# A two-layer conditioned residual kernel: the summing of x chunks, the clip, the load queue, the orders, the stores and the Newton step changed together

### What does this kernel compute?

```python
dg, db = cond @ down_gamma, cond @ down_beta          # (64, 64) each
ug, ub = cond @ up_gamma, cond @ up_beta              # (64, 256) each
w_down = down_project[None] * dg[:, None] + db[:, None]
act    = relu(einsum('bsd,bdh->bsh', x, w_down))
w_up   = up_project[None] * ug[:, None] + ub[:, None]
x      = x + (einsum('bsh,bhd->bsd', act, w_up) + x)
styles = cond @ (affine_w / sqrt(128)).T + affine_b
dcoefs = rsqrt(sum((weight[None] * styles[:, None])**2, axis=2) + 1e-8)
y      = einsum('blc,oc->blo', x * styles[:, None], weight) * dcoefs[:, None]
x      = x + clip(y + bias, -256, 256)
```

### What does the change do?

- **Chunk sum on GpSimd.** A new operation `pair_x` on GpSimd adds the two channel chunks of `hT` (128x512 elements) into `x_pair`, in two buffers. `down` is split into `down_project` (4 matmuls, as g = 0 before) and `down_sum`: ones times `x_pair`, 2 matmuls where there were 4. `down_sum` waits for `x_paired`.
- **Clip by relu.** ScalarE's `demodulate` uses Relu with a bias raised by 128, which gives the lower clip at once; `finish` takes the minimum with 256; the last copy scales by 2 and subtracts 256. `cap` of half 0 is gone. For tiles 0 and 2 ScalarE does half 1 as well; for tiles 1 and 3 to 6 VectorE keeps multiply and `clip_low`.
- **One load queue.** `up_project` and `affine_w` go to SyncE behind tile 1, the two vectors to ScalarE's queue; no load waits for anything any more.
- **x0 in four blocks**, each with its semaphore. The first transposes go block by block.
- **Tiles 5 and 6 stored in halves** (`HALVED = 5`), tile 7 in four parts of 128 KB.
- `off_sc` has two buffers; `offset_scale(4)` moves to VectorE, reading `ps_sum` directly, and `evacuate_sum(4)` goes. Tile 7's three GpSimd operations are done in two token halves each.
- **Newton step**: reciprocal and three more operations in place of four more.
- `WARM` is 8, on the ones (64x64), which wait for less than the identity.
- New orders on all engines.

```diff
-            for half in range(2):
-                blocks = slice(half * TJ // 2, (half + 1) * TJ // 2)
-                sp.dma_start(x_nat[:, 0, blocks], x_tiles[0][:, blocks]).then_inc(x_half[half], 16)
+            for j in range(TJ):
+                sp.dma_start(x_nat[:, 0, j], x_tiles[0][:, j]).then_inc(x_block[j], 16)
...
-            sp.wait_ge(x_half[0], 16)
+            for part in range(2):
+                sp.dma_start(up_sb[part * H:(part + 1) * H, :], up_project).then_inc(up_in, 16)
+            sp.dma_start(aff_sb[:], affine_w.rearrange("(c p) w -> p c w", p=P)).then_inc(aff_in, 16)
...
             for n in range(2, TILES):
-                sp.wait_ge(xT_ps, n - 1)
                 sp.dma_start(x_nat[:, n], x_tiles[n]).then_inc(x_loaded[n], 16)
...
+            def store(n):
+                parts = 1 if n < HALVED else 2
+                for part in range(parts):
+                    blocks = slice(part * TJ // parts, (part + 1) * TJ // parts)
+                    sp.wait_ge(out_ready, outs_before(n) + part + 1)
+                    sp.dma_start(out_tiles[n][:, blocks], out_nat[:, n, blocks]).then_inc(out_stored, 16)
...
+            def demodulate(t, c):
+                act.wait_ge(y_ps[c], t + 1)
                 for b in range(TB):
...
+                    last = act.activation(tokens, tokens, ACT.Relu, bias=vec_cols[:, DC + c:DC + c + 1],
+                                          scale=demod[:, c, t * TB + b:t * TB + b + 1])
+                last.then_inc(y_clipped[c], 1)
...
+            def offset_scale(t):
+                dve.wait_ge(up_ps, t + 1)
+                wait(dve, x2_ready, t - 1)
+                sums = by_batch(ps_sum[:].unsqueeze(1).to_broadcast([P, DC, T]))
+                dve.tensor_tensor(by_batch(off_sc[:, t % 2]), sums, per_batch(up_tab[:, 1, :, batches(t)]),
+                                  ALU.mult).then_inc(dve_off_scaled, 1)
...
+            def pair_x(t):
+                pool.wait_ge(xT_sb, t + 1)
+                if t == 0:
+                    pool.wait_ge(first_xT_sb, 1)
+                wait(pool, down_ps, t - 1)
+                pool.tensor_tensor(x_pair[:, t % 2], hT[:, t, 0], hT[:, t, 1], ALU.add).then_inc(x_paired, 1)
...
+            def down_sum(t):
+
+                pe.wait_ge(x_paired, t + 1)
+                for half in range(2):
+                    last = pe.matmul(down_bank(t)[half * H:(half + 1) * H, 1], ones[:], x_pair[:, t % 2, halves(half)],
+                                     start=True, stop=True)
                 last.then_inc(down_ps, 1)
```

More of the change, by code:

```diff
@@ L32, in bass_cond_resid @@
     CAP = CLAMP / 2
-    WARM = 5
+    WARM = 8
     LAST = TILES - 1
+    HALVED = 5
+    DEMOD_ON_DVE = (1, 3, 4, 5, 6)
+    OFFSET_ON_DVE = (4,)
     assert H == P // 2 and C == P and DC == 2 and TILES == 8
@@ L131, in wait, with sums_before, outs_before @@
                 eng.wait_ge(s, count)
+        def sums_before(t):
+            return sum(n not in OFFSET_ON_DVE for n in range(t))
+        def outs_before(t):
+            return t + max(0, t - HALVED)
         def batches(t):
@@ L195, in _ @@
+            store(0)
+            store(1)
+            store(2)
+            store(3)
+            store(4)
+            store(5)
+            end_store(0, 0)
+            store(6)
+            end_store(0, 1)
+            end_store(1, 0)
+            end_store(1, 1)
+            sp.wait_ge(out_stored, 16 * (outs_before(LAST) + 2 * DC))
         @block.scalar
@@ L473, in _ @@
             scale_up(3)
+            relu_low(4)
+            dve.wait_ge(newton, 4)
             demodulate(1)
-            relu_low(4)
+            clip_low(1)
             add_up(3)
-            cap(1, 1, False)
-            cap(1, 0, True)
+            finish(1, 1)
             scale_down(5)
@@ L573, in _ @@
             offset_add(1)
+            modulate(1)
             offset_scale(2)
-            modulate(1)
+            pair_x(5)
             offset_add(2)
             modulate(2)
+            pair_x(6)
             offset_scale(3)
             offset_add(3)
-            offset_scale(4)
             modulate(3)
+            pair_x(7)
             offset_add(4)
@@ L589, in _ @@
             modulate(6)
-            offset_scale(7)
-            offset_add(7)
-            modulate(7)
+            end_offset_scale(0)
+            end_offset_add(0)
+            end_modulate(0)
+            end_offset_scale(1)
+            end_offset_add(1)
+            end_modulate(1)
         @block.tensor
@@ L596, in transpose_first @@
             def transpose_first(half):
-                pe.wait_ge(x_half[half], 16)
-                for c in range(DC):
-                    for j in range(TJ // 2):
+                for j in range(TJ // 2):
+                    pe.wait_ge(x_block[half * TJ // 2 + j], 16)
+                    for c in range(DC):
                         at = half * T + c * HT + j * P
@@ L627, in transpose_out, with down_project @@
                 last.then_inc(z_ps, 1)
-            def down(t):
+            def down_project(t):
                 pe.wait_ge(xT_sb, t + 1)
@@ L636, in down @@
                     pe.wait_ge(lo_ready, 1 if t == 2 else t)
-                for g in range(2):
-                    for c in range(DC):
-                        for half in range(2):
-                            last = pe.matmul(down_bank(t)[half * H:(half + 1) * H, g], dp_sb[:, c] if g == 0 else ones[:],
-                                             hT[:, t, c, halves(half)], start=(c == 0), stop=(c == DC - 1))
+                for c in range(DC):
+                    for half in range(2):
+                        pe.matmul(down_bank(t)[half * H:(half + 1) * H, 0], dp_sb[:, c], hT[:, t, c, halves(half)],
+                                  start=(c == 0), stop=(c == DC - 1))
+            def down_sum(t):
+                pe.wait_ge(x_paired, t + 1)
+                for half in range(2):
+                    last = pe.matmul(down_bank(t)[half * H:(half + 1) * H, 1], ones[:], x_pair[:, t % 2, halves(half)],
+                                     start=True, stop=True)
                 last.then_inc(down_ps, 1)
@@ L737, in _ @@
             pe.wait_ge(ones_ready, 1)
+            for _ in range(WARM):
+                pe.matmul(ps_y[0:H, 0, 0:H], ones[:], ones[:], start=True, stop=True)
+            pe.wait_ge(ones_ready, 2)
             pe.wait_ge(ident_ready, 1)
-            for _ in range(WARM):
-                pe.matmul(ps_y[:, 0, 0:P], ident[:], ident[:], start=True, stop=True)
             transpose_first(0)
@@ L744, in _ @@
             transpose_first(1)
+            down_project(0)
             down_tables()
-            down(0)
             transpose_in(1, 0)
+            down_sum(0)
             transpose_affine()
             up_tables()
-            down(1)
+            down_project(1)
+            down_sum(1)
             transpose_in(2, 0)
@@ L755, in _ @@
             up(0)
+            transpose_in(3, 0)
+            down_project(2)
+            down_sum(2)
+            transpose_weight()
             styles()
-            down(2)
-            transpose_weight()
             up(1)
-            transpose_in(3, 0)
+            transpose_in(4, 0)
             norms()
-            transpose_in(4, 0)
-            down(3)
+            transpose_in(5, 0)
+            down_project(3)
+            down_sum(3)
             up(2)
```

310 lines of the change are left out of this document (164 added, 146 removed).

### What does the profiler show before the change?

How to read it: one execution, slowest core, us unless ns; L and a number is a source line. 1 busy time by engine, 2 the same in 40 slices (tenths; PEclk the granted TensorE clock), 3 DMA queues, 4 the chain that set the end, 5 groups by cost and what they waited for, 6 DMA issues and landing times.

```text
span 84.5 us, 1272 instructions
## 1 busy us (share of the span) xinstructions
PE 75.7 (89%) x414; PEld 48.9 (58%) x414; DVE 64.1 (76%) x113; ACT 49.0 (58%) x114; POOL 52.4 (62%) x34
## 2 busy tenths in 40 slices
PE   2999999959899999999999999999999999699600
PEld 2954868728756358555853664475655445499300
DVE  1001546896999988996999799989989999997700
ACT  0752454846673276829649668718887659515710
POOL 5700300099919999999898905996999999400000
PEclk9999999999999999999999999999999999999997
DMA  1999980800474000160000007002507600071586
GB/s 13 299 254 336 289 252 0 255 1 0 105 223 168 0 0 0 39 217 0 0 8 0 0 0 248 0 0 80 176 0 244 232 20 0 0 248 63 185 288 208
DMA packets 9805, 9.41 MB, mean 111 GB/s; under 512 B 964, under 2 KB 9736, under 8 KB 9800
## 3 DMA queue, kind: packets, MB, share of 16 engines
q1 hardware_dynamic: 9320, 8.98, 33.0%
q0 software_dynamic: 112, 0.26, 1.1%
q10 hardware_dynamic: 368, 0.10, 0.5%
HBM read 5.15 MB, written 4.19 MB: 110 GB/s over the span
## 4 chain that ended last, share of the span: by engine, by line
PE 35%; POOL 21%; issue 12%; DVE 8%; DMA 7%; ACT 7%; POOLq 3%; SPq 2%; DVEq 0%
POOL hT L556 11%; PE ps_y L662 8%; DMA x_nat<-in_x_dram 7%; POOL off_sc L550 6%; PE ps_io L614 6%; PE ps_down L640 4%; POOL xm L562 3%; PE ps_up L650 3%; DVE hT L359 3%; ACT ps_y L229 3%; PE ps_up L673 2%; POOLq L40 2%; PE ps_y L640 2%; PE ps_up L651 2%; PE ps_io L625 2%
## 5 line engine op out<-in xcount | busy, mean ns | idle before, releaser
L550 POOL TENSOR_TENSOR off_sc<-act_sum,up_tab 128x1024 f32<-128x1024 f32 x8 | 15.2, 1902 | 13.7 <-ACT act_sum L223 13.5
L662 PE MATMUL ps_y<-xm,wT 128*128 128x512 f32 x48 | 21.9, 595 | 0.0
L556 POOL TENSOR_TENSOR hT<-hT,off_sc 128x1024 f32<-128x1024 f32 x8 | 19.0, 2370 | 0.5 <-DVE hT L359 0.2
L229 ACT ACTIVATE ps_y<-ps_y,vec_cols,demod 128x64 f32<-128x64 f32 x48 | 14.7, 387 | 6.4 <-PE ps_y L662 6.4
L562 POOL TENSOR_TENSOR xm<-hT,style 128x1024 f32<-128x1024 f32 x8 | 15.2, 1902 | 0.4
L662 PEld LDWEIGHTS ps_y<-xm,wT 128*128 128x128 f32 x48 | 8.7, 190 | 8.8 <-issue 8.7
L235 ACT ACTIVATE out_nat<-ps_io 128x1024 f32<-128x1024 f32 x7 | 7.2, 1026 | 6.9 <-PE ps_io L625 6.8
L353 DVE TENSOR_TENSOR ps_up<-ps_up,up_tab 128x1024 f32<-128x1024 f32 x8 | 9.8, 1224 | 1.4 <-PE ps_sum L652 1.4
L359 DVE TENSOR_TENSOR hT<-ps_up,hT 128x1024 f32<-128x1024 f32 x8 | 9.8, 1222 | 0.2
L211 ACT ACTIVATE hT<-ps_io 128x1024 f32<-128x1024 f32 x7 | 7.2, 1029 | 4.4 <-PE ps_io L614 4.3
L376 DVE SCALAR_TENSOR_TENSOR z<-ps_y,hT 128x512 f32<-128x512 f32 x12 | 8.1, 681 | 0.0
(11 more groups left out here) (104 smaller groups left out, 107.2 us busy)
## 6 DMA issues: line engine op xcount, KB each, us to landing
x_nat<-in_x_dram SPq DMA_DIRECT2D x7, 512.0 KB, 3.6
out_dram<-out_nat SPq DMA_DIRECT2D x7, 512.0 KB, 3.0
x_nat<-in_x_dram SPq DMA_DIRECT2D x2, 256.0 KB, 3.2
out_dram<-out_nat SPq DMA_DIRECT2D x2, 256.0 KB, 3.4
w_sb<-in_L_cond_weight_dram SPq DMA_DIRECT2D x1, 256.0 KB, 5.2
up_sb<-n_L_cond_up_project_dram POOLq DMA_DIRECT2D x2, 64.0 KB, 4.7
aff_sb<-in_L_cond_affine_w_dram POOLq DMA_DIRECT2D x1, 128.0 KB, 5.4
ugb_sb<-in_L_cond_up_gamma_dram SPq DMA_DIRECT2D x1, 128.0 KB, 4.6
```

The lines of the kernel that those rows point to most:

```text
L229: last = act.activation(tokens, tokens, ACT.Identity, bias=vec_cols[:, DC:DC + 1], scale=demod[:, 0, t * TB + b:t * TB + b + 1])
L550: pool.tensor_tensor(by_batch(off_sc[:]), sums, per_batch(up_tab[:, 1, :, batches(t)]), ALU.mult).then_inc(off_scaled, 1)
L556: pool.tensor_tensor(hT[:, t], hT[:, t], off_sc[:], ALU.add).then_inc(x2_ready, 1)
L662: last = pe.matmul(y_bank(t, o), wT[:, c, o * P:(o + 1) * P], xm[:, t % 3, c], start=(c == 0), stop=(c == DC - 1))
```

### How long did it take before?

| | |
|---|---|
| median of 3 runs | 86.71 us (86.51 to 87.25) |
| the profiled execution | 86.61 us; its span 84.5 us |
| busy TensorE, VectorE, ScalarE, GpSimd | 75.7, 64.1, 49.0, 52.4 us |
| granted TensorE clock, mean of the span | 0.994 |
| read from and written to HBM | 5.15 MB and 4.19 MB |

### Did it help?

The kernel now needs 4.3% less time.

The changed kernel takes 83.11 us (median of 4 runs, 82.80 to 83.43) against 86.78 for the kernel before on the same chip (4 runs, 86.51 to 87.25): a ratio of 0.957, 95% interval [0.951, 0.964], so 4.3% faster. The forecast was 81.2 us, in a range of 79.5 to 84.0. Executions of one kernel lie up to 3 us apart here, those of the kernel before on some chips in two groups (86.5 to 87.9 and 88.5 to 89.4, the upper one never profiled), and the ratios compare the quicker group of both kernels. Stages are taken from one profiled execution of each kernel.

What follows compares the result with a forecast made beforehand. TensorE's own list of work was taken to set the pace. 0.7 us at the start, 0.95 to the first `linear` and 3.8 behind cut the span from 84.5 to 79.2; with 2.1 beside it, rounded, 81.2 us, range 79.5 to 84.0.

Steps and rivals of the forecast that it cites:

- rival 1: GpSimd becomes the bound after tile 4 and its hand-overs add up, 0.3 a tile: 83.3 us, chance 0.22.
- the core: Two of four ones matmuls go from TensorE: 0.96 falls to 0.48 a tile, 3.84 us over eight tiles.
- A to B: TensorE's list from the first `linear` (A) to `end_linear(0,0)` (B): 42.7 us, from 24.8 to 67.5.
- the level lists: GpSimd's list reaches tile 7's first half at 67.6, TensorE's at 67.5; GpSimd has no idle time left.
- rivals 2, 3 and 4: Pairs keep TensorE waiting, 85.0, chance 0.07; x0's blocks land late, 82.2, 0.05; ungated loads share the engines, 88.2, 0.05.
- Loads land in the order of their issue: Argument against rival 4: `weight`, issued behind x1, landed at 9.9, after x1's 8.44.
- rival 4: Ungated loads share the engines, x2 lands 7 us late; sign: x2 landing behind 12; 88.2 us, chance 0.05.
- The rule weighed: Each transfer has a fixed part, so four x0 blocks land later than two halves; the trace's overlap spoke against it.
- the end: From the last copy's end to the span's end: 3.4 us, bounds 2.5 and 3.8, against 3.83 before.
- From tile 1's transposes to the first `linear`: TensorE's stretch falls from 17.95 to 17.0 us, so the first `linear` starts at 24.8.
- Start: Tile 1's transposes start at 7.8 instead of 8.49, by 0.7 us, with x1 landing at 7.2 to 7.8.
- VectorE's step: VectorE's work falls by 6.5 us from 64.1, to under three quarters of the span, `add_up` in time every tile.

Runs made afterwards that it cites:

- e3: The changed kernel with four ones matmuls a tile on `hT` again and no pair adds on GpSimd: 86.76 us, ratio 0.981 to the kernel before.
- g1: The changed kernel with the pair adds of tiles 5 to 7 done twice on GpSimd: 86.02 us, against 86.95 for the kernel before.
- f1: e5 with x0 loaded in two halves instead of four blocks: 81.47 us, ratio 0.934 to the kernel before.
- e5_again: The program of e5 run again, beside f1 and f2 on one chip: 82.06 us, ratio 0.942 to the kernel before.
- f2: e5 with tiles 5 and 6 stored whole and the last tile in two stores of 256 KB: 82.96 us, ratio 0.952 to the kernel before.
- e5: The changed kernel with five identity matmuls as warm-up and the small table matmuls ahead of `down_project(0)`: 82.07 us, ratio 0.940 to the kernel before.
- a0: The changed kernel unaltered, timed again on another chip: 82.75 us, ratio 0.951 to the kernel before.
- e1: The changed kernel with the old warm-up, five matmuls of the 128x128 identity: 83.29 us, ratio 0.956 to the kernel before.
- e4: The changed kernel with small loads on their old queues and later tiles' loads waiting as before, x0 still in four blocks: 83.54 us, ratio 0.960 to the kernel before.
- e7: The changed kernel with nine in-place caps put back on VectorE: 86.23 us, ratio 0.993 to the kernel before.

### Why was the prediction right, and where it was wrong?

**The number: inside the range by luck.** 83.11 lies above the forecast's own bounds, 79.5 to 82.6. The range reached to 84.0 for the sake of rival 1, whose price of 83.3 lies nearest to the result; but what rival 1 names was not seen: no lateness of GpSimd made TensorE wait. What filled its place, a late clock at the start, stands in no rival.

**Right: the core.** The halved ones are an edit of the list of the pacing engine and come out as that: 32 records instead of 64, 0.43 a tile, 3.4 over eight tiles at the full level against 3.84 taken. The term was too large by a tenth since the halved step takes 0.53 and not half of 0.96. A to B was to be 42.7 and is 43.1. Of the 3.41 that it fell from 46.49, 1.72 are four halved steps (e3), 0.87 the transposes of tile 5, which moved ahead of A, and 0.73 the wait for tile 7's `modulate`, which is gone; what took that wait away was not tried by itself.

**Right: the level lists.** A pair takes 1.28 (1.25 taken from between two rows), and GpSimd from its pair of tile 4 at 24.11 on stands idle once in its timeline:

```profile
58.62 1.90 POOL L586 TENSOR_TENSOR off_sc<-act_sum,up_tab 128x1024 f32<-128x1024 f32 x1 [0.54 <-ACT act_sum L255]
```

The first half of tile 7 was ready at 70.17, the second at 73.65, and TensorE came at 70.97 and 73.79 without waiting. Rival 1 (hand-overs add up) did not come, but g1 shows how near it was: some 1.1 us of slack.

**Right: rivals 2, 3 and 4 did not come.** No bracket names `x_pair`. On the one queue x1, `weight` and x2 land in the order of their issue (8.54, 11.3, 13.2) and not together. "Loads land in the order of their issue" was too strong all the same: the first up table, issued 0.5 behind x1, landed before it, at 7.73. x2 was behind the 12 named as a sign of rival 4, but tile 2's transposes at 14.70 have no bracket; in f1, where they start at 12.64, x2 landed at 12.51, 0.1 ahead. x0's blocks are the nearest to a rival: the third landed at 4.75 and TensorE waited 0.39 for it, and the fourth landed at 5.12, where the second half of before landed at 4.69. The rule weighed and set aside there, a fixed part for each transfer, worked out from figures of the Trainium skill ("DMA: Bandwidth & Descriptors", section Bandwidth), has the sign right, by way of the issues: in the timeline of SyncE four took 1.82 and two 0.94, and f1, with two, is ahead of e5_again by 0.6 us. At the other end of the kernel it does not help: there f2's larger stores end 0.1 to 0.5 later behind the last copy.

**Right way, too pessimistic: the end.** Up to the last copy's end 8.3, as forecast, by two errors that cancel: the wait of 0.5 for tile 7's second half did not come, and from the last `linear` on TensorE waits 1.08 for VectorE's last `finish`. From there the row of before gave 3.83 and 3.4 was taken, with 2.5 as the lower bound; it is 2.3. f2 shows 0.1 to 0.5 of this for the small stores, the rest was not tried by itself.

**Wrong: the start.** The step that failed is "From tile 1's transposes to the first `linear`", with "Start" ahead of it: every distance in them was taken from rows of before, where the clock was up at 5.03, and `WARM` and the blocks were put at nothing. The rows carried a state of the engine that the changed start does not reach. With f1, the same work at the full level, the 3.1 us of lateness at A split into 2.1 (27.89 - 25.83) for the clock with its hole, and 1.0 that remains at the full level (25.83 - 24.8): 0.24 at tile 1's start, and 0.8 in the stretch, where of the two waits 0.21 and 0.36 stayed (0.3 was kept), the four ones steps take 0.53 to 0.58 (0.48 was taken), and the transposes of tiles 1 and 3 take 1.02 and 1.00 for the 0.87 of a running list, with 0.2 lost ahead of tile 3's. x1's landing, taken as 7.2 to 7.8, was 8.54: hidden behind the late clock in the kernel after, 0.66 of waiting in e5.

What made the clock late is not shown. In the kernel before TensorE worked from 1.6 to the rise at 5.0 almost without a break, with the larger warm-up; in the kernel after it had a smaller one and brackets of 0.39 and 0.69. Of the eight profiles with the small warm-up or the open hole (after, a0, e1 to e4, e7, g1) none had the full level before 9.9; of the five with neither (before, e5, e5_again, f1, f2) three had it at 5.0, 5.9 and 6.5, two at 10.4 and 10.6. These are few executions, and what decides in a single one stays open. The Trainium skill's "TensorE: Matmul & The Clock Gate", Part 1, says of the number of slow matmuls that it is "run-variable", the same kernel giving different counts; e5 and e5_again, one program with the rise at 5.88 and at 10.44, agree. It adds that the ramp is below 1% of a typical span; here 2.1 us of 81.6 are 2.5%, and the measurement decides.

**Wrong: VectorE's step.** "That is under three quarters of the span" was true of the whole (74%) and said nothing of the stage, where it is busy 8.6 to 9.5 of each 10 us. The 6.5 us taken off it are right as a sum of durations (69.6 to 63.2), but operations that follow each other overlap in part, and the busy time fell by only 4.1, from 64.1 to 60.0. What left VectorE got no term in the sum, and putting nine caps back costs 3.2 us with the rest of the change in place (e7). A to B came out near because it was priced by TensorE's list alone, as if the others kept up, and with VectorE relieved they do. The reading that from 26.44 on TensorE's own list sets the pace left out that VectorE was as full there before, 9.4 to 9.6 of each 10 us from 40 to 70. With the caps back and the ones halved, e7 is 0.7% faster than before.

### What carries over to other kernels?

When the pacing engine's list is cut, write down the other engines' lists for the same stage, not for the whole span, and read the chain that ended last beside the busy shares: here two more engines had only some 1 and 2 us of slack. Take no duration of the start from a kernel with another start. Of the starts tried here, small real work in the hole ahead of `down_project(0)` was 0.7 us better and a large warm-up was not; two early issues fewer ahead of x1 gave 0.6 more. What the size of the last stores is worth was not settled.
